# A slot-attention and expert block: prologue reordered by group, context scaled before its transposes

## The diff under test

The context is loaded by group (four loads, not three), its sums of squares come first on ScalarE, and VectorE multiplies it by `rstd_c` in place (`scale_ctx`) before TensorE turns it; the scale then leaves the values, `neg_max` and the exponentials. The two powers of a group on GpSimd become one of twice the width. The layer norm of group 0 is applied by VectorE, that of groups 1 to 3 by ScalarE. The evictions of `score_w` and `v` move from VectorE to ScalarE. The order of the jobs is new on every engine: those of group 0 are first; `turn_update(0)` stands after `update(0)`, `score(1)` and two jobs; the last two `slots0T` and the last scores stand within steps 0 and 1. The steps from 2 on keep their order. Cut to its core:

```diff
-        jobs = [("ctxT", 0, 1, "act"), ("params", 0, 0, "dve"), ("slots0T", 0, 4, "act"), ("score_w", 0, 5, "dve"),
-                ("ctxT", 1, 2, "act"), ("ctxT", 2, 3, "act"), ("router", 0, 6, "dve"), ("v", 0, 7, "dve"),
-                ("slots0T", 1, 4, "act"), ("whhT", 0, 5, "dve"), ("score_w", 1, 3, "dve"), ("wihT", 0, 6, "dve"),
-                ("v", 1, 7, "dve"), ("slots0T", 2, 4, "act"), ("v", 2, 7, "dve"), ("score_w", 2, 5, "dve"),
-                ("v", 3, 6, "dve"), ("slots0T", 3, 4, "act")]
-        FIRST = 7
-        SECOND = 13
+        jobs = [("params", 0, 0, "dve"), ("ctxT", 0, 4, "act"), ("slots0T", 0, 1, "act"), ("score_w", 0, 6, "act"),
+                ("router", 0, 0, "dve"), ("v", 0, 3, "act"), ("whhT", 0, 4, "dve"), ("wihT", 0, 5, "dve"),
+                ("ctxT", 1, 7, "act"), ("slots0T", 1, 2, "act"), ("score_w", 1, 6, "act"), ("v", 1, 7, "act"),
+                ("ctxT", 2, 4, "act"), ("ctxT", 3, 5, "act"), ("score_w", 2, 6, "act"), ("score_w", 3, 7, "act"),
+                ("v", 2, 4, "act"), ("v", 3, 5, "act"), ("slots0T", 2, 1, "act"), ("slots0T", 3, 3, "act")]
...
             def rstd_x(g):
-                pool.wait_ge(S["ve0_ok"], g + 1)
-                power(rs0[:, g * GB:(g + 1) * GB], ve0[:, g * GB:(g + 1) * GB], GB, S["rs0_ok"])
-            def rstd_slots(g):
                 pool.wait_ge(S["sqe_ok"], g + 1)
-                power(rstd[:, g * GB:(g + 1) * GB], sq0[:, g * GB:(g + 1) * GB], GB, S["rstd0_ready"])
-            def rstd_ctx(g):
-                c = slice(g * GB, (g + 1) * GB)
-                pool.wait_ge(S["csum_ok"], g + 1)
+                power(rr0[:, g].rearrange("p k b -> p (k b)"), vs0[:, g].rearrange("p k b -> p (k b)"), 2 * GB,
+                      S["rr0_ok"])
+            def rstd_ctx(done, g0, g1):
+                c = slice(g0 * GB, g1 * GB)
+                pool.wait_ge(S["csum_ok"], g1)
                 pool.tensor_scalar(cms[:, c], csum[:, c], 1.0 / D, RMS_EPS, ALU.mult, ALU.add)\
                     .then_inc(S["cms_ok"], 1)
-                pool.wait_ge(S["cms_ok"], g + 1)
-                power(rstd_c[:, c], cms[:, c], GB, S["rstdc_ok"])
+                pool.wait_ge(S["cms_ok"], done + 1)
+                power(rstd_c[:, c], cms[:, c], (g1 - g0) * GB, S["rstdc_ok"])
...
+            rstd_ctx(0, 0, 1)
             rstd_x(0)
-            rstd_slots(0)
+            rstd_ctx(1, 1, 2)
             rstd_x(1)
-            rstd_ctx(0)
-            rstd_slots(1)
+            rstd_ctx(2, 2, 4)
+            split_first(0)
             rstd_x(2)
-            rstd_ctx(1)
+            split_first(1)
             rstd_x(3)
-            rstd_slots(2)
-            split_first(0)
-            rstd_ctx(2)
-            rstd_slots(3)
-            rstd_ctx(3)
-            for g in range(1, G):
-                split_first(g)
+            split_first(2)
...
             state_diff(0)
+            split_first(3)
...
-                    b0, n = CT0[part], NCT[part]
-                    src, dst = bank[bk][:, 0:n * M], ctxT[:, b0:b0 + n, :].rearrange("p b m -> p (b m)")
+                    src, dst = bank[bk][:, 0:GB * M], ctxT[:, c, :].rearrange("p b m -> p (b m)")
                 elif what == "slots0T":
-                    src = bank[bk][:]
-                    dst = slotsT[:, part * GB:(part + 1) * GB, :].rearrange("p b k -> p (b k)")
+                    src, dst = bank[bk][:], slotsT[:, c, :].rearrange("p b k -> p (b k)")
+                elif what == "score_w":
+                    act.wait_ge(S["cols_ok"], 1)
+                    nc.scalar.activation(score_w[:, c, 0:M], bank[bk][:, 0:GB * M].rearrange("p (b m) -> p b m", m=M),
+                                         ACT.Copy, scale=cols[:, 6:7]).then_inc(S["pre_act"], 1)
+                    return
+                elif what == "v":
+                    src, dst = bank[bk][0:M, :].rearrange("p (b d) -> p b d", d=D), v_one[:, c, 0:D]
...
+            def apply_x(g):
+                act.wait_ge(S["nmr0_ok"], g)
+                for b in range(g * GB, (g + 1) * GB):
+                    j = b - g * GB
+                    last = nc.scalar.activation(slots0[:, b, :], x_tok[:, b, :], ACT.Identity, bias=nmr0[:, b:b + 1],
+                                                scale=rr0[:, g, 0, j:j + 1])
+                last.then_inc(S["slots0_act"], 1)
             context_squares(0)
-            for i in (0, 2, 4, 5):
+            context_squares(1)
+            for i in (1, 2, 3, 5):
                 take(i)
-            context_squares(1)
-            for i in (8, 9):
-                take(i)
+            context_squares(2)
+            context_squares(3)
+            apply_x(1)
...
-                    b = ORDER[s] * GB + j
                     last = nc.scalar.activation(probs[:, s % 2, j, :], turn_ps[0:M, j * K:(j + 1) * K], ACT.Exp,
-                                                bias=nmax[:, j:j + 1], scale=rstd_c[:, b:b + 1],
-                                                accum_out=zsum[:, j:j + 1])
+                                                bias=nmax[:, j:j + 1], accum_out=zsum[:, j:j + 1])
...
             exps(0)
-            take(11)
-            context_squares(2)
-            context_squares(3)
-            take(13)
-            take(17)
+            for i in (8, 9, 10, 6, 7, 11, 12, 13):
+                take(i)
             act.wait_ge(S["biases_ok"], 1)
             act.wait_ge(S["ld_g"], 32)
             act.wait_ge(S["tg_ok"], 1)
             nc.scalar.activation(tg[:], gts[:], ACT.Tanh).then_inc(S["tg_ok"], 1)
-            for s in range(NS - 1):
+            update_hi(0)
+            for i in (14, 15, 16, 17):
+                take(i)
+            exps(1)
+            hidden_n(0)
+            gates_rz(0)
+            apply_x(2)
+            take(18)
+            candidate(0)
+            apply_x(3)
+            update_hi(1)
+            exps(2)
+            take(19)
+            hidden_n(1)
+            gates_rz(1)
+            for s in range(2, NS - 1):
...
-                    pe.wait_ge(S["ident_ok"], 2)
-                    pe.wait_ge(ld_ctx[part], 16)
-                    for n in range(NCT[part]):
-                        last = nc.tensor.transpose(bank[bk][:, n * M:(n + 1) * M], ctx_tok[:, CT0[part] + n, :],
+                    pe.wait_ge(S["ctx_scaled"], part + 1)
+                    for j in range(GB):
+                        last = nc.tensor.transpose(bank[bk][:, j * M:(j + 1) * M], ctx_tok[:, part * GB + j, :],
                                                    ident[0:M, 0:M])
                 elif what == "slots0T":
-                    pe.wait_ge(S["slots0_ok"], part + 1)
...
-            for i in range(FIRST):
+            for i in range(6):
                 prepare(i)
             pe.wait_ge(*taken(job("slots0T", 0)))
+            pe.wait_ge(*taken(job("score_w", 0)))
             pe.wait_ge(*taken(job("router", 0)))
             score(0)
-            for i in range(FIRST, FIRST + 2):
+            prepare(6)
+            prepare(7)
+            turn_scores(0)
+            for i in range(8, 12):
                 prepare(i)
-            turn_scores(0)
-            for i in range(FIRST + 2, SECOND):
-                prepare(i)
+            pe.wait_ge(*taken(job("v", 0)))
             pe.wait_ge(*taken(job("slots0T", 1)))
+            pe.wait_ge(S["vones_ok"], 2)
+            update(0)
             pe.wait_ge(*taken(job("score_w", 1)))
             score(1)
-            def rest():
-                for i in range(SECOND, len(jobs)):
-                    prepare(i)
-                pe.wait_ge(*taken(len(jobs) - 1))
-                pe.wait_ge(*taken(job("v", 3)))
+            prepare(12)
+            prepare(13)
+            turn_update(0)
+            prepare(14)
+            turn_scores(1)
+            for i in range(15, 18):
+                prepare(i)
+            pe.wait_ge(*taken(job("score_w", 2)))
+            gate_hn(0)
+            pe.wait_ge(*taken(job("whhT", 0)))
+            pe.wait_ge(*taken(job("v", 3)))
+            gates_h(0)
+            pe.wait_ge(*taken(job("wihT", 0)))
+            gates_x(0)
+            pe.wait_ge(S["exp_done"], 2)
+            prepare(18)
+            update(1)
+            pe.wait_ge(*taken(job("slots0T", 2)))
+            score(2)
+            turn_scores(2)
+            turn_update(1)
+            prepare(19)
+            gate_hn(1)
+            gates_h(1)
+            gates_x(1)
+            pe.wait_ge(*taken(job("slots0T", 3)))
+            score(3)
             def step(s):
-                if s > 1:
-                    turn_state(s - 2)
+                turn_state(s - 2)
                 update(s)
-                if s == 0:
-                    turn_scores(1)
-                    rest()
                 if s + 2 < NS:
                     score(s + 2)
-                if s:
-                    turn_scores(s + 1)
+                turn_scores(s + 1)
                 turn_update(s)
...
-            def apply_x(g):
```

(166 more changed lines are left out.)

## The computation

```python
s  = layernorm(x)
Pn = rmsnorm(ctx, input_norm_w)
k, v = Pn @ Wk.T, Pn @ Wv.T
for _ in range(3):
    q = rmsnorm(s, slot_norm_w) @ Wq.T
    a = softmax(q @ k.T * D**-0.5, axis=slots)       # 128 slots x 77
    a = a / (sum(a, axis=context) + 1e-6)
    s = gru_cell(a @ v, s)                           # r, z, n from wih, whh, bih, bhh
x  = x + tanh(g_xattn) * s
top = top_2(softmax(layernorm(x) @ Wg)), at most 640 rows an expert
x  = x + tanh(g_ffn) * sum(gate * expert_e(layernorm(x)))    # gelu(a) * g, W_in, W_out
```

## The kernel as it stood

| | |
|---|---|
| time, median of 3 executions | 268.93 us (265.34 to 272.3) |
| profiled execution: its time, its span | 266.46 us, 264.7 us |
| mean granted TensorE clock, share of full | 0.853 |
| busy: PE, DVE | 175.4 us (66%), 168.2 us (64%) |
| busy: POOL, ACT | 146.8 us (55%), 116.9 us (44%) |

### Its profile

How to read it: one execution, slowest core, us unless ns; L and a number is a source line. 1 busy time by engine, 2 the same in 40 slices (tenths; PEclk the granted TensorE clock), 3 DMA queues, 4 the chain that set the end, 5 groups by cost and what they waited for, 6 DMA issues and landing times.

```text
span 264.7 us, 3806 instructions
## 1 busy us (share of the span) xinstructions
PE 175.4 (66%) x1082; PEld 150.9 (57%) x1082; DVE 168.2 (64%) x547; ACT 116.9 (44%) x355; POOL 146.8 (55%) x151
## 2 busy tenths in 40 slices
PE   2774889998989989799832000069994888787000
PEld 2463778887878878566422000069993878676000
DVE  2789659999999998987997070014550434343495
ACT  4264167876787877347502030034452345243000
POOL 5656981367756657714878777200767265455600
PEclk9999799999999999959975555558999599999755
DMA  6899300000000000000111111212442341401867
GB/s 191 213 390 404 154 0 0 2 1 1 2 1 0 2 0 1 0 4 20 41 52 41 51 41 61 77 48 91 150 141 62 108 147 47 138 29 42 278 189 204
DMA packets 20502, 22.69 MB, mean 86 GB/s; under 512 B 2601, under 2 KB 15237, under 8 KB 20481
## 3 DMA queue, kind: packets, MB, share of 16 engines
q1 hardware_dynamic: 13941, 16.07, 18.7%
q0 software_dynamic: 2304, 4.27, 4.8%
q10 hardware_dynamic: 4236, 2.10, 2.8%
HBM read 11.27 MB, written 11.68 MB: 87 GB/s over the span
## 4 chain that ended last, share of the span: by engine, by line
PE 40%; issue 17%; DVE 16%; ACT 10%; DMA 6%; another core or an unknown queue 4%; POOL 4%; POOLq 1%; SPq 0%; DVEq 0%; ACTq 0%
PE bank L803 6%; PE bank L805 6%; PE bank L804 6%; PE bank L977 5%; PE bank L754 4%; ACT probs L554 3%; POOL windows L471 3%; DVE rhn L1124 3%; PE bank L768 2%; PE bank L830 2%; ACT rows_sb L616 2%; PE bank L798 2%; PE bank L789 2%; PE bank L947 2%
## 5 line engine op out<-in xcount | busy, mean ns | idle before, releaser
L493 POOL DMA_INDIRECT shares<-y,idx x35 | 34.6, 989 | 41.5 <-ACT y L681 32.4
L1409 DVE TENSOR_TENSOR hid<-act_a,bank 128x384 f32<-128x384 f32 (+1 forms) x32 | 15.6, 487 | 40.7 <-ACT act_a L670 30.8
L471 POOL DMA_INDIRECT windows<-rows_sb,dest x32 | 32.1, 1004 | 15.8 <-issue 7.9
L803 PE MATMUL bank<-winT_hi,w_in_hi 128*128 128x384 f32 (+1 forms) x64 | 22.9, 358 | 6.4 <-issue 2.5
L977 PE MATMUL bank<-wout_w,hid 128*128 128x128 f32 x160 | 22.4, 292 | 5.5 <-DVE hid L1409 5.5
L947 PE MATMUL bank<-ident,win 128*128 128x128 f32 x40 | 6.5, 299 | 28.9 <-DMA win<-windows 28.9
L977 PEld LDWEIGHTS bank<-wout_w,hid 128*128 128x128 f32 x160 | 20.6, 204 | 6.7 <-DVE hid L1409 6.7
L670 ACT ACTIVATE act_a<-bank 128x384 f32<-128x384 f32 (+1 forms) x32 | 14.0, 439 | 20.5 <-PE bank L805 10.7
L554 ACT ACTIVATE probs<-bank,nmax,rstd_c 77x128 f32<-77x128 f32 x48 | 21.3, 452 | 2.5 <-DVE nmax L1092 2.5
L947 PEld LDWEIGHTS bank<-ident,win 128*128 128x128 f32 x40 | 5.5, 158 | 29.3 <-DMA win<-windows 29.0
L804 PE MATMUL bank<-winT_lo,w_in_hi 128*128 128x384 f32 (+1 forms) x64 | 20.8, 324 | 0.0
(11 more groups left out here) (184 smaller groups left out, 532.1 us busy)
## 6 DMA issues: line engine op xcount, KB each, us to landing
windows<-blank SPq DMA_DIRECT2D x8, 330.0 KB, 6.3
win<-windows SPq DMA_DIRECT2D x8, 330.0 KB
win_w<-in_L_ffn_W_in_dram SPq DMA_DIRECT2D x8, 256.0 KB
shares<-zeros SPq DMA_DIRECT2D x4, 512.0 KB, 5.8
share_in<-shares SPq DMA_DIRECT2D x4, 512.0 KB, 4.2
x_tok<-in_x_dram ACTq DMA_DIRECT2D x4, 256.0 KB, 4.9
wout_w<-in_L_ffn_W_out_dram SPq DMA_DIRECT2D x8, 128.0 KB
late<-zeros SPq DMA_DIRECT2D x4, 256.0 KB, 5.5
```

The costliest lines, as they stand in the source:

```text
L471: pool.indirect_dma_start(windows, bass.IndirectOffsetOnAxis(dest[:, b, k:k + 1], 0), rows_sb[:, b, :], None, bounds_check=E * WIN - 1, oo ...
L493: pool.indirect_dma_start(rows_to, bass.IndirectOffsetOnAxis(idx[:, e % 2, c:c + 1], 0), y[:, e % 2, c, :], None, bounds_check=last_row, o ...
L803: nc.tensor.matmul(out, w_hi, x_hi, start=start, stop=False)
```

## On the chip

Run time went up by 3.0%.

The changed kernel took 275.11 us (272.12 to 277.67), the kernel before 267.58 us (263.26 to 274.47, ten executions, with the three of the table above among them); the ratio is 1.0304, 95% interval 1.0234 to 1.0375. It is slower by 3%. The profiled execution has a span of 272.6 us against 264.7, and a mean granted clock of 0.823 against 0.853.

What follows compares the result with a forecast made beforehand. TensorE was taken to set the pace in the recurrence, with order binding the kernel ahead of it. Gains of 1.4 us (earlier loop start) and 2.2 us (loop) sum to 3.6, from 268.93 to about 265.3 us, range 260.5 to 269.0.

Steps and rivals of the forecast that it cites:

- the loop would start 1 to 2 us earlier: Entry into the steady loop after steps 0 and 1: 1 to 2 us earlier, entered in the forecast as 1.4 us.
- Step 0 was to win time: Step 0 of the recurrence: the first gates were to end at 34 us instead of 38.
- the sum: Total forecast gain: 1.4 us from the earlier loop start plus 2.2 us inside the loop, 3.6 us.
- The wait for ScalarE inside steps 0 and 1: After the first gates: a wait for ScalarE to apply, turn and copy groups 2 and 3; no separate size given.
- The first exponentials at 17.7 us: ScalarE ahead of the loop: first exponentials at 17.7 us, much as before, behind two groups of context squares and one application.
- not at about 26: Ahead of the loop: the first update was to be turned at about 26 us, instead of 33.58.
- The gain in the loop: Steady loop: context scaled beforehand removes an operation on the chain four times, 4 x 0.55 = 2.2 us.
- the scaling of the maximum: Loop operation of 0.55 us, claimed on the chain in one of every two steps and gone after the change.
- the rest moves forward unchanged: Routing and experts behind the loop: claimed to move forward unchanged, adding no term of their own.
- The strongest rival: ScalarE's queue holds TensorE in steps 0 and 1; loop 6 us later, about 274 us; slower by over 2%: 0.08.

## Afterwards

### Why the prediction was wrong

It said 265.3 us, within 2% of 268.93; the change is 3% slower.

- **That the loop would start 1 to 2 us earlier** was wrong, and this is the step that failed: it starts 10.5 us later, and that is the main cause of the slower time. The first turned state of the loop came at 56.57 us instead of 46.05. Of the delay, 3.7 us lie ahead of the first update (the product of the values with the first probabilities, 24.84 for 21.14) and 7.0 in step 1 (15.05 for 8.07). Step 0 was to win time, with its products ended at 34 us; it took as long as before, and they ended at 41.5.
- **The halved clock was left out of the sum.** TensorE's waits of 1.99 and 1.13 us ahead of the first update were followed by a clock at half from about 23 to 36 us, where the kernel before had it for 3.4 us. With products that nobody reads put into the gaps, the clock stayed at 1.00, step 0 took 12.3 us instead of 16.7, and the loop was entered 4.8 us earlier. This is the largest part that one edit shows. 1.64 us of it lie in step 1, whose products began at half clock in the changed kernel and whose waits the filled gaps left as they were.
- **The wait for ScalarE inside steps 0 and 1** was foreseen, but too small. The norm of a group takes 1.64 us there, starts only behind the gates of step 0 and the candidate, and TensorE waited 1.73 and 0.81 us for groups 2 and 3. With them set up ahead of step 0's products step 1 took 9.6 us, but the loop was entered only 2.8 us earlier, since step 0 and what stands ahead of it grew. By the traces the 7.0 us of step 1 are 3.05 of longer waits (3.95 for 0.90), 1.64 of clock, and for most of the rest work that was moved into it, two turned groups and one `score`.
- **The first exponentials at 17.7 us**: they came at 19.70, though the maximum was ready at 18.3, because squares and a norm on ScalarE stand ahead; the norm was priced at VectorE's 1.11 us. Behind them the probabilities waited for two contexts on VectorE, to 24.00. So the first update was turned at 30.76 us, not at about 26. Normalizing the probabilities first brought the loop forward by 1.75 us.
- **These parts don't add up.** With three such edits in one kernel the loop was entered 4.9 us earlier, not 9.4: the wait moved into step 0 and the clock fell there again. That kernel took 0.5% more than the one before (interval -0.5 to +1.6%), as the shorter loop makes up for part of the late start. The other 5.6 us were not taken apart by a run, and to that extent the cause is read from the trace only: 3.2 of them lie ahead of the first update, where the first exponentials still start at 20.18 us, for 18.03 before the change.
- **The gain in the loop** was of the right kind and a little larger than forecast: 3.3 us in nine turned states, for 2.2 in twelve steps. Its reason was misread: it was put down to the scaling of the maximum, 0.55 us on the chain in every second step. With the multiplication of the maximum put back alone the loop kept its 58.4 us; with the exponentials' scale back as well it took 61.85, as before (61.54). The steps differ by whether VectorE's reset of the gate starts ahead of GpSimd's copy of the state: it takes 0.69 us if so, 1.8 if not, and these 1.8 us stood on the same chain before the change. With the maximum multiplied, it is the exponentials' scale, 0.09 us in each of four, that makes the reset late in every second step; whether the scale does so alone was not tried.
- **That the rest moves forward unchanged**: by the profiles the experts' part took 2.6 us more, with the same instructions. Over six profiles with these instructions it varied from 92.2 to 94.9 us, so it stays open whether that is scatter. So it does for the stretch before it, from the ninth turned state on, which was 2.0 us shorter and varied from 62.6 to 64.9 over eight profiles.
- **The strongest rival** in the prediction, ScalarE's queue holding TensorE in steps 0 and 1 and a loop 6 us late for 274 us, had the right direction and one of the causes, and a chance of 0.08 was too small. That its time is only 1 us off is luck: the loop was 10.5 us late, the clock was not in it, and the later parts gave 2.6 us back on balance.

The Trainium skill, "ScalarE: Activation LUTs", section "What ACT_TABLE_LOAD costs", says that each per-partition pointer operand adds about 93 ns to an activation. The trace agrees: 452 ns with scale and bias before, 361 with the bias alone, both in the loop.

The Trainium skill, "SBUF — State Buffer", section "Who interferes with whom", says that a VectorE instruction with two inputs in SBUF contends with a GpSimd instruction that reads SBUF, that the shared pair of ports is an exclusive lock, and that the order of issue decides who blocks. The trace agrees: the reset, with two inputs in SBUF, took 1.79 us when it started 0.04 us behind GpSimd's copy, and 0.69 us when it started ahead; the copy then took 1.64 us for 1.28.

### What to carry to other kernels

When work is reordered to bring one chain forward, list for each engine what its fixed sequence now puts ahead of that chain, with the price on the engine that does it, and look at the gaps that TensorE is left with: here they cost its clock, and that cost more than any single wait. A small operation in a balanced loop can be worth more or less than its own length, here by whether an instruction of VectorE starts ahead of one of GpSimd; test it with the operation put back. If whole times scatter by 1%, compare landmarks in the traces.

### What the runs showed of the hardware

- TensorE's clock came down to half after gaps of 1.99 and 1.13 us with a short burst between them, and stayed at 1.00 in the same stretch with the gaps filled. It came down again after waits of 1.73, 0.67, 0.74 and 0.81 us, but not after the same four in the kernel with the earlier gaps filled.
- On GpSimd a power of 128x4 numbers took 1.05 us and one of 128x8 1.63, and the first layer norm's scale, behind the context's power and joined with a second one, came at 9.46 us instead of 7.55.
- VectorE's scaling of a 77x512 context took 0.68 to 0.70 us, and 1.76 us the one time that it started while GpSimd was copying the state (0.68 when it started 0.07 us ahead of the copy); a statistic of 128x4 took 1.12 us beside such a copy instead of 0.17.
